# Four pieces instead of two: a graph kernel whose VectorE adds edge rows in quarters, with one more tile of rows gathered ahead

**Profile.** How to read it: one execution, slowest core, us unless ns; L and a number is a source line. 1 busy time by engine, 2 the same in 40 slices (tenths; PEclk the granted TensorE clock), 3 DMA queues, 4 the chain that set the end, 5 groups by cost and what they waited for, 6 DMA issues and landing times.

```text
span 444.7 us, 4843 instructions
## 1 busy us (share of the span) xinstructions
PE 417.3 (94%) x1668; PEld 299.0 (67%) x1674; DVE 326.6 (73%) x614; ACT 147.7 (33%) x218; POOL 240.7 (54%) x215
## 2 busy tenths in 40 slices
PE   0999999999999999999999899999799999599996
PEld 0788888888888887884444344477568888485844
DVE  5786342113599996895899979659999987999713
ACT  3851211314131332559545521112315130604200
POOL 3033005710777878876777877778787877510000
PEclk9999999999999999999999999999999999879999
DMA  8989946999755376869777666788889899277111
GB/s 326 367 326 388 423 174 229 415 412 347 246 208 183 112 259 189 285 209 319 220 263 249 202 203 205 258 295 293 290 286 359 291 344 415 89 251 316 64 55 71
DMA packets 40456, 116.02 MB, mean 261 GB/s; under 512 B 13625, under 2 KB 13625, under 8 KB 34672
## 3 DMA queue, kind: packets, MB, share of 16 engines
q1 hardware_dynamic: 14400, 64.07, 38.8%
q0 software_dynamic: 21760, 43.26, 29.2%
q10 hardware_dynamic: 4272, 8.39, 4.9%
HBM read 125.93 MB, written 17.86 MB: 323 GB/s over the span
## 4 chain that ended last, share of the span: by engine, by line
PE 32%; DMA 18%; DVE 17%; POOL 16%; issue 15%; ACT 1%; POOLq 0%; DVEq 0%
DMA gath<-q_ho,q_index 8%; PE bank L946 7%; PE bank L947 7%; PE bank L948 7%; POOL gath L1273 6%; POOL gath L1266 5%; DVE gath L667 5%; DMA pairs_ho<-logit,cell 4%; PE wa_places L1199 3%; POOL pairs_ho_odd L1285 3%; DVE gath L670 3%; DMA pairs_ho_odd<-logit,cell 3%; PE bank L1159 3%; DMA gath<-q_oo,q_index 2%; DVE g_raw L608 2%
## 5 line engine op out<-in xcount | busy, mean ns | idle before, releaser
L946 PE MATMUL bank<-w_hi,h_t 128*128 128x512 f32 x368 | 144.3, 392 | 1.9 <-DVE g_raw L608 1.9
L948 PE MATMUL bank<-w_hi,h_t 128*128 128x512 f32 x368 | 143.3, 389 | 0.0
L947 PE MATMUL bank<-g_raw,h_t 128*128 128x512 f32 x368 | 143.2, 389 | 0.0
L667 DVE TENSOR_TENSOR gath<-gath 128x512 f32<-128x512 f32 x110 | 71.1, 687 | 32.8 <-DMA gath<-q_ho,q_index 27.5
L608 DVE TENSOR_TENSOR g_raw<-raw,w_hi 128x512 fp32r<-128x512 f32 x96 | 60.3, 688 | 41.9 <-ACT w_hi L365 41.9
L365 ACT ACTIVATE w_hi<-raw 128x1024 fp32r<-128x1024 f32 x48 | 48.3, 1060 | 116.5 <-PE bank L948 66.3
L1273 POOL DMA_INDIRECT gath<-q_ho,q_index x56 | 65.7, 1173 | 37.3 <-DMA q_ho<-stage 20.4
L946 PEld LDWEIGHTS bank<-w_hi,h_t 128*128 128x128 f32 x368 | 69.1, 188 | 17.7 <-issue 1.9
L948 PEld LDWEIGHTS bank<-w_hi,h_t 128*128 128x128 f32 x368 | 69.1, 188 | 14.5
L947 PEld LDWEIGHTS bank<-g_raw,h_t 128*128 128x128 f32 x368 | 69.1, 188 | 14.3 <-issue 0.2
L1266 POOL DMA_INDIRECT gath<-p_ho,i_src x45 | 49.4, 1097 | 46.9 <-DMA p_ho<-stage 33.4
(11 more groups left out here) (165 smaller groups left out, 385.5 us busy)
## 6 DMA issues: line engine op xcount, KB each, us to landing
raw<-w_chunks SPq DMA_DIRECT2D x40, 1024.0 KB, 7.4
gath<-x SPq DMA_DIRECT2D x4, 512.0 KB, 4.9
h_dram<-h_sb SPq DMA_DIRECT2D x1, 2048.0 KB, 12.1
p_ho<-stage ACTq DMA_DIRECT2D x2, 1024.0 KB, 9.9
p_oo<-stage ACTq DMA_DIRECT2D x2, 1024.0 KB, 6.4
q_oo<-stage ACTq DMA_DIRECT2D x2, 1024.0 KB, 11.9
x_place<-x SPq DMA_DIRECT2D x2, 1024.0 KB, 7.9
out<-partial SPq DMA_DIRECT2D x8, 256.0 KB, 2.0
```

What stands on the lines that cost most here:

```text
L667: i = nc.vector.tensor_tensor(p[:, cols], p[:, cols], q[:, cols], ALU.add)
L946: nc.tensor.matmul(to, hi, w_high, start=first, stop=False)
L947: nc.tensor.matmul(to, hi, w_low, start=False, stop=False)
L948: return nc.tensor.matmul(to, lo, w_high, start=False, stop=last)
```

**Old kernel.**

| what | us |
|---|---|
| median of 3 runs (lowest, highest) | 444.05 (442.48, 445.95) |
| the profiled execution | 446.62 |
| its span, first to last instruction | 444.7 |
| TensorE busy | 417.3 (94%) |
| VectorE busy | 326.6 (73%) |
| GpSimd busy | 240.7 (54%) |
| ScalarE busy | 147.7 (33%) |
| 110 adds of `edges` on slots, 128 x 512 | 71.1, 0.687 each |
| 56 gathers of HO Q rows, issue on GpSimd | 65.7, 1.173 each |

**Task.**

```
h = max(layernorm(x), 0)
feat = [h[src], h[dst]]                                  # 8704 x 2048
e = relu(feat @ W_kind + b_kind)                         # kind: hh, oo, ho
logit = e @ W_a + b_a                                    # one number per edge
ex = exp(logit - max over the edges of the same dst)
alpha = ex / (sum of ex over the edges of the same dst)
z = segment_sum(alpha * h[src], dst)                     # 512 x 1024
out = x + relu([h, z] @ W_node + b_node)                 # W_hn: nodes 0-127, W_on: the rest
```

**Change tried.** Six edits. `edges` adds in four pieces of 256 columns for tiles 0 to 49 (`FINE`), in two of 512 from 50 on. `AHEAD` takes one more tile, 16, whose P rows go to `wa`'s place in SBUF once W_a is in PSUM. SP loads `wa` anew behind chunk 19, when tile 16 is done, and `weigh_hh` waits for that. SP's loads of chunks 36 and 37 move behind the OO blocks and the reload of x, to those of 38 and 39. `peak_ho` moves ahead of tile 62.

```diff
+FINE = 50
-AHEAD = tuple(range(SLOTS, SLOTS + 11))
+AHEAD = tuple(range(SLOTS, SLOTS + 12))
...
         wa = sb("wa", [P, D], f32)
+        early_p += [wa[:, :]]
...
@@ SP, the loop over chunks
+                if c == PH_HH + 4:
+                    sp.wait_ge(s_logit, AHEAD[-1] + 1)
+                    sp.dma_start(wa[:, :], w_a.to_broadcast((P, D))).then_inc(s_const, 16)
...
             sp.dma_start(early_rows[:, :, :], blocks(h_dram)[:, 0:3]).then_inc(s_hrows, 16)
-            load(PH_Z)
-            load(PH_Z + 1)
             sp.wait_ge(s_wused, PH_Z - 2)
...
-            load(PH_Z + 2)
-            load(PH_Z + 3)
+            for c in range(PH_Z, CHUNKS):
+                load(c)
...
@@ VectorE, edges(n)
-                for cols in (slice(0, HALF), slice(HALF, D)):
+                width = D // (4 if n < FINE else 2)
+                for cols in (slice(at0, at0 + width) for at0 in range(0, D, width)):
                     i = nc.vector.tensor_tensor(p[:, cols], p[:, cols], q[:, cols], ALU.add)
                 i.then_inc(s_esum, 1)
...
@@ VectorE, weigh_hh(half)
+                dve.wait_ge(s_const, 48)
...
@@ VectorE's list
             tiles(1)
             g_lo(0)
-            tiles(2)
+            tiles(1)
             peak_ho()
-            tiles(3)
+            tiles(4)
             weigh_exps(0)
...
@@ GpSimd, gathers ahead
             for n in AHEAD:
                 at = column(n)
+                if n == AHEAD[-1]:
+                    pool.wait_ge(s_wa, 1)
```

**Forecast.** VectorE's last edge tile, paced by GpSimd's issuing, was taken to set the end. Peak -2.94, P row -1.27, pieces -2.1 and +0.7 sum to -5.6 us: 444.05 becomes 438.4, range 435.0 to 445.0.

**Outcome.** The edit saved 1.3% of the run time.

The changed kernel takes 438.8 us (median of 4 runs, 436.73 to 439.46), the kernel before on the same chip 444.25 (442.48 to 445.95): a ratio of 0.987, 95% interval 0.9825 to 0.9914. The forecast was 438.4. The profiled execution took 439.46 us, 7.16 less than that of before. All ratios here are formed of undisturbed executions alone, so they can differ a little from the ratio of the medians beside them.

What follows compares the result with a forecast made beforehand.

Steps and rivals of the forecast that it cites:

- What bounds the kernel: T, the end of VectorE's last edge tile, sets the end; from tile 17 on GpSimd's issuing is the pace.
- Price of the pieces: VectorE's four-piece adds cost 0.14 us a tile, mostly hidden in gather waits; 0.7 us charged for five tiles.
- Gain of the pieces: GpSimd's hits (instructions held up by VectorE's adds) shrink with smaller pieces: 0 to 4.2 us gained, 2.1 taken.
- a hit ends at the next boundary: GpSimd held by adds resumes at the next piece boundary, so 9.4 us of hits become 5.2.
- My sign of being wrong: The forecast is wrong if GpSimd's hits by the adds last as long as before; no size given.
- P row of tile 16: Its gather, issued early into wa's place, leaves GpSimd's loop: 1.27 us gained.
- the rival of the landings: Waits for scatter and last-gather landings eat GpSimd's lead; T gains 1.6 us, 442.4 us; chance 0.14.
- The peak: The HO peak, one tile earlier, fills VectorE's wait before tile 62: 2.94 us gained.
- the condition that I had set: The peak's move gains only 1.0 us at worst without other GpSimd gains; a lead of 1.9 us restores all.
- Loads and reload: Moving two MB of weight loads to the end and reloading wa on SP's queue: nothing counted, nothing charged.
- the slower rival: GpSimd does not get in between pieces of VectorE's adds, so hits grow: +6.0 us, 450.0; chance 0.10.

Runs made afterwards that it cites:

- e2: The changed kernel with two pieces for every tile instead of four for the first fifty: 442.47 us, ratio 0.9947.
- e10: The changed kernel with the weight splits from chunk 9 on in pieces of 256 columns instead of 512: 436.58 us, ratio 0.9837.
- e1: The kernel before with only the adds of tiles 0 to 49 cut into four pieces of 256 columns: 439.42 us, ratio 0.9891.
- e6: The changed kernel with the first fifty tiles' rows added in eight pieces of 128 columns: 447.55 us, ratio 1.0104.
- e9: The kernel before with only tile 16's P rows gathered ahead into wa's place and wa loaded again: 445.01 us, ratio 0.9968.
- e3: The changed kernel with the HO peak back behind tile 62: 441.58 us, ratio 0.9929.
- e5: The kernel before with only the HO peak moved one tile earlier: 444.8 us, ratio 0.9994.
- e4: The changed kernel with the loads of chunks 36 and 37 back where they were: 439.55 us, ratio 0.9878.
- e13: The kernel before with only four-piece adds for the first fifty tiles and 256-column splits from chunk 9 on: 436.11 us, ratio 0.9748.

**Why the prediction was right, and where it was not.**

The time was right to 0.4 us, and so was the mechanism in the main: GpSimd's instructions are held by adds of two SBUF operands, and pieces of 256 columns hold them less. That the sum came so close is luck: the pieces were to bring 1.4 us net and brought 3.4 on top of the rest, the rest was to bring 4.2 and brought 2.4 (e2). Between the profiles T fell by 7.0 us, not by 5.6.

**What bounds the kernel**: right for both kernels. T set the end, GpSimd's issuing set T. With both holders made smaller (e10) VectorE's own work took over, and not yet TensorE, which came within 1 us of it.

**Price of the pieces**: right, 0.14 a tile. The 0.7 us that I charged for the five fine tiles behind tile 45 was not paid: VectorE still waits 2.00 us at 354.29, in front of the peak, and the tiles lie under that cover.

**Gain of the pieces**: the mechanism right, the term too small. I took 2.1 us, net 1.4. The runs say 4.9 alone (e1, 1 - 0.9891 of 445; 2.3 to 7.4 by its interval) and 3.4 on the rest of the change (after against e2). Two things failed. I counted hits between 157 and 314 us only, 9.4 us; from tile 5 on they are 12.5. And I took the middle between no gain and the rule "a hit ends at the next boundary". The sums come near that rule at 256 columns: the four kernels with pairs throughout have 12.51, 11.29, 10.65 and 11.12 us of hits (mean 11.4), the five with four pieces whose profile is read 5.79, 8.54, 7.57, 7.91 and 6.63 (mean 7.3). That is 0.64 of it, where 0.34 / 0.61 = 0.56 was the rule. But by the table under e6 this is two things that nearly cancel: the wait for the first end falls to 0.37 of what it was (11.7 to 4.3 us), more than by the rule, and the missed ends, which the rule leaves out, take back 2.3 to 4.4 us.

My sign of being wrong, hits that last as long as before, came as I had worded it: counted from 0.06 us they are fewer, 16 in after instead of 32, of much the same mean. But GpSimd's instructions meet the adds as often (48 start inside a train, 46 in before); 28 of the 48 go on behind the end of a piece with less than 0.06 us lost, 3 of the 46 in before, and the mean wait of one that meets the adds falls from 0.29 to 0.13 us. Why so many starts fall just before an end of a piece is open; that the two engines' rhythms play a part is not excluded.

**P row of tile 16**: -1.27 is neither found nor refuted. Alone it is between -3.1 and +0.2 us, which holds both -1.27 and nothing. For the rival of the landings speak the pauses between tiles 5 and 16, 4.37 us instead of 1.74 (e9); up to tile 65 they come to no more than in before, 4.6 against 5.1. I had written that GpSimd stands idle when this gather is issued, and so it does; what I had not considered is that its transfer may meet the last stores of Q, for which GpSimd then waits. That it costs 1.4 us there is what the profiles suggest, and not shown.

**The peak**: it fills the wait before tile 62, as forecast, but -2.94 is not shown as its size. By the ratios of e3 and after (0.9929, 0.987) it is 2.6 us, by their intervals anything from 0 to 5.3; the wait that returns in e3 is 1.60. Alone (e5) the gain is within 2 us of nothing, and there VectorE waits 0.58 and 1.00 for gathers behind the peak: the condition that I had set, a lead of GpSimd for the last gathers, is seen in this, in one profile.

**Loads and reload**: I counted nothing, and nothing can be told (e4 for the loads, e9 for the reload with the row). TensorE waits neither for its last weights nor for the HH weighing in after.

So the 5.8 us of the change (1 - 0.987 of 445) are 2.4 for all the rest (e2) and 3.4 for the pieces on top of it, or 4.9 for the pieces (e1) and 0.9 for all the rest on top of them. Each of these is uncertain by 2 to 3 us. That the parts don't add up is therefore not shown; if they don't, a reason may be that the peak's move pays only with the lead that the pieces give. e3, with the row and without the peak's move, is no faster than e1, which has neither, and e10, with row, peak and loads, no faster than e13, which has none of them: in both pairs the intervals overlap. Beside fine adds and fine splits no use of the other edits is shown.

**The chances**: the slower rival was the right mechanism at the wrong size. It needs smaller pieces than these, not merely more of them. What I could not have read from before is where between 512 and 128 columns the best lies; among one, two, four and eight pieces it is four.

Single profiles need care here: 20 of before's 23 executions in one series spread from 440.08 to 446.65 us, and hits and pauses differ from one kernel with the same adds to the next by 2 to 3 us. A sum against one profile, as that of where GpSimd gained, carries that much.

**What to carry to other kernels.**

Where GpSimd issues indirect DMAs at the pace of the kernel, look at every VectorE instruction with two SBUF operands, not only those next to it: cutting adds and splits from 512 to 256 columns cost VectorE 0.07 us an instruction and gave 2.5%, cutting the adds to 128 lost it all again. Try the piece size on both sides of the guess. When a transfer is moved ahead of a wait, see whether the transfer that ends that wait comes later for it; here that stayed open.

**What the runs showed of the hardware.**

- An indirect DMA of GpSimd that meets a VectorE instruction with two SBUF operands goes on at the end of a piece, and ends 0.83 to 0.91 us behind it, whatever the piece's size: seen at 1024 columns, 512, 256 and 128.
- It can miss ends. With pieces that start 0.20 us apart one missed six in a row and waited 1.33 us, and 21 gathers and scatters missed at least one (e6); with 0.34 three to seven did in a profile, with 0.61 none to two (one waited 1.0 us, at 190.76 in the earlier trace rows). All are counted from tile 5 to tile 50.
- While a VectorE instruction with one operand in SBUF and one in PSUM runs (the weighing), it is not held: at most 0.02 us above bare in 45 cases of after.
- Back-to-back adds cost 0.07 us an extra instruction down to 128 columns: 1.22, 1.29, 1.43 and 1.69 to 1.70 us for one, two, four and eight.
